# Windowed attention and MLP: logits by source position, chunks of two lags, GELU in place, running maximum in PSUM

## The edit

Logits are indexed by source position: for lag group g only the first T - 8g columns are used, and the stored rows start at column 0. A chunk is two lags (v and v + 4 of a group) by both halves. The GELU writes over its input, in rings of four for each branch, which TensorE's contraction sets free. GpSimd makes all damage differences, at full width T, from a copy with the bias added (`dsub`); lag 63, outside the pair's range for the first chunk, comes from one precomputed column (`gcol`). The running maximum over groups is kept in the PSUM bank PD; sixteen small DMAs shift it in place of the weights' shift. The transposition becomes a matmul with a permutation, and all of its evictions are VectorE's.

```diff
-LPAD = 8
+LPAD = 64
-DVE_DAMAGE = (0, 12, 20, 24)
...
-ZV_RING, ZP_RING, G_RING = 2, 2, 4
+ZV_RING, ZP_RING = 4, 4
...
+        def pair_at(buf, kind, lag, dims):
+            full = pair[buf][:, 2 * T * kind:]
+            return bass.AP(pair[buf], full.offset + lag, [list(full.ap[0])] + dims)
+        def slot_rows(ring, n, size, c):
+            _, _, w, first = chunk_parts(c)
+            return ring[:, n % size, T * 2 * first:].rearrange("p (s t) -> p s t", t=T)[:, :, 0:w]
...   # SyncE: 16 shifts of the maximum, the shifts of the weights are gone
+            def shift_max(v):
+                sp.wait_ge(gmax_ready, v["batch"])
+                for f in range(2):
+                    for l in range(8):
+                        r = slice(64 * f + 8 * l, 64 * f + 8 * l + 8)
+                        sp.dma_start(t1[r, :], gmax[r, 8 - l:8 - l + T]).then_inc(shifted, 16)
...   # GpSimd
-                    wait(pool, g_ready, NACT * (it if n >= ZP_RING else it - 1) + ACT_INDEX[old] + 1)
-                    dt_ = pair[par][:, DMG, half, LPAD + t0:LPAD + T]
-                    o = zp[:, n % ZP_RING, 0:4 * w].rearrange("p (i t) -> p i t", i=4)
-                    pool.tensor_tensor(o, shifted_rows(pair[par], DMG, half, pr, w),
-                                       dt_.unsqueeze(1).to_broadcast([P, 4, w]), ALU.subtract).then_inc(zp_ready, 1)
+                    wait(pool, g_used, NACT * (it if c >= ZP_RING else it - 1) +
+                         ACT_INDEX[(DMG, (c - ZP_RING) % NCH)] + 1)
+                    n = 2 - first
+                    later = pair_at(par, DMG, 8 * g + v + 4 * first, [[4, n], [T, 2], [1, T]])
+                    now = dsub[par][:, :, :].unsqueeze(1).to_broadcast([P, n, 2, T])
+                    o = zp[:, c % ZP_RING, 2 * T * first:].rearrange("p (i f t) -> p i f t", f=2, t=T)
+                    pool.tensor_tensor(o, now, later, ALU.subtract).then_inc(zp_ready, 1)
...   # VectorE
-                    for i in range(4):
...
+                    for i in range(first, 2):
+                        lag = 8 * g + v + 4 * i
+                        ins = dve.scalar_tensor_tensor(out=z[:, i, :, 0:w], in0=pair_at(par, BOND, lag, [[T, 2], [1, w]]),
+                                                       scalar=relR[:, 63 - lag:64 - lag], in1=PA[:, :, 0:w],
+                                                       op0=ALU.add, op1=ALU.add)
...
+                def copy_d(b, buf, i):
+                    dve.wait_ge(d_copied, 2 * b + i + 1)
+                    dve.tensor_scalar(dsub[buf][:, 1 - i, :], PD[:, :], cols[:, 2:3], None,
+                                      ALU.add).then_inc(dsub_ready, 1)
...   # maximum over groups: one strided reduction by quarters becomes a running maximum
-                    dve.tensor_reduce(t1[:, P * a:P * a + P], lv[:, :, P * a:P * a + P].rearrange("p g t -> p t g"),
-                                      AX.X, ALU.max).then_inc(gmax_ready, 1)
+                        dve.tensor_tensor(PD[:, t0:], lv[:, g, 0:T - t0], PD[:, t0:], ALU.max).then_inc(run_max, 1)
...   # ScalarE
-                    bias = cols[:, 2:3] if kind == DMG else 0.0
-                    act.activation(gl[:, n % G_RING, 0:4 * w], z, ACT.Gelu, bias=bias).then_inc(g_ready, 1)
+                    z = slot_rows(ring, c, size, c)
+                    act.activation(z, z, ACT.Gelu, bias=0.0).then_inc(g_ready, 1)
...   # its evictions of the transposed weights go to VectorE; TensorE:
-                        mm = pe.transpose(w[:, P * g:P * g + P], esh[:, tt % 2, 4 * i + g, :], ident[:, :])
+                        c0 = T * (4 * i + g) + P * tt
+                        mm = pe.matmul(w[:, P * g:P * g + P], logit[buf][:, c0:c0 + P], perm[:, :], start=True, stop=True)
...   # places in the order of work
-POOL_AT = {"rstd1": V2 + 10, "norm1": V3 + 0, "rstd2": V4 + 0, "norm2": V4 + 0}
+POOL_AT = {"rstd1": V2 + 13, "norm1": V3 + 0, "rstd2": V4 + 4, "norm2": V4 + 4}
```

More of the change, by code:

```diff
@@ L236, in block_kernel @@
         g_ready = sem("g_ready")
+        gcol_ready = sem("gcol_ready")
+        dsub_ready = sem("dsub_ready")
+        run_max = sem("run_max")
         g_used = sem("g_used")
@@ L241, in block_kernel @@
         exp_done = sem("exp_done")
-        shifted = [sem(f"shifted{i}") for i in range(2)]
+        shifted = sem("shifted")
         z_written = [sem(f"z_written{i}") for i in range(TT)]
@@ L288, in chunk_parts, with pair_row @@
         def chunk_parts(c):
[L290 to L306, removed]
+            g, v = c // 4, c % 4
+            return g, v, T - 8 * g, (1 if c == 0 else 0)
+        def pair_row(buf, kind, half):
+            return pair[buf][:, T * (2 * kind + half):T * (2 * kind + half + 1)]
+        def pair_at(buf, kind, lag, dims):
[4 more added lines that the diff above has]
+            return ring[:, n % size, T * 2 * first:].rearrange("p (s t) -> p s t", t=T)[:, :, 0:w]
+        wvec = zp[0:16, 0, 0:35]
+        wposr = zp[0:16, 0, 64:80]
+        wposrep = zp[0:16, 0, 128:256]
+        relt = zp[0:16, 0, 256:320]
+        rep = zp[0:16, 0, 384:512]
+        wdt = zp[:, 1, 0:256].rearrange("p (a c) -> p a c", a=2)
+        bdg = zp[:, 2, 0:256].rearrange("p (f c) -> p f c", f=2)
         @block.sync
@@ L403, in body @@
                     v["stored"] = fixed(16 * (b + 1))
+                    v["max_transposed"] = fixed(bank_use(b, "maxT", COUNTED_BY_BLOCKS) + 1)
                     v["evicted"] = [fixed(bank_use(b, f"ev{t}b") + 1) for t in range(TT)]
-                    v["transposed"] = [fixed(bank_use(b, f"ev{t}b", COUNTED_BY_BLOCKS) + 1) for t in range(2)]
                     v["block"] = [fixed(NB * b + k - 1) for k in range(NB)]
@@ L416, in body @@
                 if att:
-                    wait(sp, band_used, v["multiplied"])
+                    if isinstance(it, int) and it == 1:
+                        sp.wait_ge(scratch_zero, 64)
                     if isinstance(it, int) and it == 1:
                         sp.wait_ge(later_zero, 1)
+                    shift_max(v)
+                    sp.wait_ge(w_ready[BANK["maxT"]], v["max_transposed"])
                     sp.dma_start(xTv[:, LAGS:LAGS + T], x_cols(this_cols)).then_inc(xv_in, 16)
[L421 to L424, removed]
+                    wait(sp, band_used, v["multiplied"])
                     scratch_write(v, 0)
-                    shift(v, pp, 2)
                     scratch_write(v, 1)
-                    shift(v, pp, 3)
                     scratch_write(v, 2)
@@ L465, in _ @@
                                     channel_multiplier=1))
[L466 to L469, removed]
+            link(pool.memset(perm[:, :], 0.0))
+            pv = perm[:, :].rearrange("p (f h l) -> p f h l", f=2, l=8)
+            link(pool.affine_select(out=pv, in_=pv, compare_op=ALU.not_equal, fill=1.0, base=0,
+                                    pattern=[[-64, 2], [-1, 8], [-8, 8]], channel_multiplier=1))
+            link(pool.memset(selm[:, :, :, :], 0.0))
+            for v in range(4):
+                sv = selm[:, :, v, 8 * v:8 * v + 8]
+                link(pool.affine_select(out=sv, in_=sv, compare_op=ALU.not_equal, fill=1.0, base=0,
+                                        pattern=[[-8, 2], [-1, 8]], channel_multiplier=1))
             link(pool.memset(m8[:, :], 1.0))
@@ L485, in _, with differences @@
             pool.memset(vpad[:, :, :, :, :], 0.0).then_inc(later_zero, 1)
-            pool.memset(logit[1][:, :], 0.0).then_inc(later_zero, 1)
             def body(it, par):
-                def differences(n, c):
-                    g, half, pr, t0, w = chunk_parts(c)
-                    if n == 0:
+                def differences(c):
+                    g, v, w, first = chunk_parts(c)
+                    if c == 0:
                         pool.wait_ge(d_copied, 2 * it + 2)
-                    old = POOL_CHUNKS[(n - ZP_RING) % NPOOL]
-                    wait(pool, g_ready, NACT * (it if n >= ZP_RING else it - 1) + ACT_INDEX[old] + 1)
-                    dt_ = pair[par][:, DMG, half, LPAD + t0:LPAD + T]
-                    o = zp[:, n % ZP_RING, 0:4 * w].rearrange("p (i t) -> p i t", i=4)
-                    pool.tensor_tensor(o, shifted_rows(pair[par], DMG, half, pr, w),
-                                       dt_.unsqueeze(1).to_broadcast([P, 4, w]), ALU.subtract).then_inc(zp_ready, 1)
+                        pool.wait_ge(dsub_ready, 2 * it + 2)
+                    wait(pool, g_used, NACT * (it if c >= ZP_RING else it - 1) +
[5 more added lines that the diff above has]
+                    pool.tensor_tensor(o, now, later, ALU.subtract).then_inc(zp_ready, 1)
                 def inverse_deviation(b, var, stats, rows, shifted_var, step_done, result, done):
@@ L522, in body @@
                 for k in range(NSLOT):
-                    if exists(it, 0) and (DMG, k) in POOL_CHUNKS:
-                        differences(POOL_CHUNKS.index((DMG, k)), k)
+                    if exists(it, 0) and k < NCH:
```

(102 more changed lines are left out.)

144 lines of the change are left out of this document (58 added, 86 removed).

## The computation

```
# 16 sequences, T = 512, 128 channels, 16 heads; disp has 16 channels per head, so 256 in two halves of 128
disp   = x @ W_disp                                   # per head, 16 wide
strain = disp[t - 63 + j] - disp[t]                   # window of 64 positions, zeros before the start
bond   = gelu(strain @ W_strain + rel_emb @ W_pos) @ W_bond
damage = sigmoid(gelu(strain @ W_dmg + b_dmg) @ W_dmg_out + b_dmg_out)
logits = bond - 10 * damage                           # positions before the start: -inf
attn   = softmax(logits over the 64 lags) @ values @ W_cproj
x = layernorm(x + attn)
x = layernorm(x + mlp(x))                             # gated, two hidden layers of 512, ternary weights
```

## Where the time went without the edit

| | before |
|---|---|
| time, median of 3 runs | 2576.61 us (2576.23 to 2578.98) |
| profiled execution, its own time / span | 2576.66 us / 2574.9 us |
| TensorE (PE) busy | 2094.9 us, 81% |
| VectorE (DVE) busy | 2017.2 us, 78% |
| ScalarE (ACT) busy | 2239.7 us, 87% |
| GpSimd (POOL) busy | 1866.5 us, 72%; 1756.9 us of it the damage differences |
| mean granted TensorE clock | 0.931 of full speed |
| chain that ended last, by engine | POOL 41%, issue 23%, PE 11%, DVE 11%, ACT 10% |

### One profiled run, no edit

How to read it: one execution, slowest core, us unless ns; L and a number is a source line. 1 busy time by engine, 2 the same in 40 slices (tenths; PEclk the granted TensorE clock), 3 DMA queues, 4 the chain that set the end, 5 groups by cost and what they waited for, 6 DMA issues and landing times.

```text
span 2574.9 us, 52479 instructions
## 1 busy us (share of the span) xinstructions
PE 2094.9 (81%) x20460; PEld 793.3 (31%) x20460; DVE 2017.2 (78%) x3002; ACT 2239.7 (87%) x1586; POOL 1866.5 (72%) x596
## 2 busy tenths in 40 slices
PE   5666767897979889897988989798898978888776
PEld 1111212242322323232332423233232323324343
DVE  6887978889697988969788896979789697977221
ACT  6999998998989999998989989898999989997311
POOL 8896877878686877868687786868778686875001
PEclk9898989999999999999999999899999999999998
DMA  3003324160422416052241605224160522416420
GB/s 132 1 9 62 83 49 96 17 120 14 91 59 50 100 22 125 5 99 51 50 101 22 123 5 99 51 50 100 22 124 5 99 51 50 96 24 121 88 53 8
DMA packets 495874, 162.53 MB, mean 63 GB/s; under 512 B 406656, under 2 KB 489728, under 8 KB 495104
## 3 DMA queue, kind: packets, MB, share of 16 engines
q1 hardware_dynamic: 495616, 158.99, 31.3%
HBM read 82.92 MB, written 42.47 MB: 49 GB/s over the span
## 4 chain that ended last, share of the span: by engine, by line
POOL 41%; issue 23%; PE 11%; DVE 11%; ACT 10%; SPq 2%; DMA 2%; POOLq 0%; ACTq 0%; DVEq 0%
POOL zp L497 39%; ACT gl L779 7%; DVE zv L601 6%; PE W L1021 5%; SPq L355 2%; PE LD L928 1%; PE LB L928 1%; PE W L1008 1%; DMA band<-band_scratch 1%; POOL res L504 1%; DVE t L633 1%; DVE logit L646 1%; ACT logit L794 1%; ACT ev L803 1%; DVE t L663 1%
## 5 line engine op out<-in xcount | busy, mean ns | idle before, releaser
L497 POOL TENSOR_TENSOR zp<-pair 128x2048 f32<-128x2048 f32 (+6 forms) x448 | 1756.9, 3945 | 475.5 <-ACT gl L779 451.9
L601 DVE SCALAR_TENSOR_TENSOR zv<-pair,relR,PA 128x512 f32<-128x512 f32 (+7 forms) x2048 | 1322.9, 712 | 211.3 <-ACT gl L779 208.0
L779 ACT ACTIVATE gl<-zv 128x1856 f32<-128x1856 f32 (+7 forms) x512 | 928.0, 1812 | 73.4 <-DVE zv L601 38.4
L779 ACT ACTIVATE gl<-zp,cols 128x2048 f32<-128x2048 f32 (+6 forms) x448 | 852.2, 1902 | 18.0 <-POOL zp L497 13.4
L928 PE MATMUL LD<-gl,ctr 128*32 128x512 f32 (+7 forms) x4096 | 552.0, 614 | 164.8 <-ACT gl L779 112.4
L928 PE MATMUL LB<-gl,ctr 128*32 128x512 f32 (+7 forms) x4096 | 554.6, 615 | 102.5 <-ACT gl L779 70.0
L1021 PE MATMUL W<-hid,h2t 128*128 128x512 f32 x512 | 239.2, 607 | 20.3 <-ACT hid L828 20.3
L1021 PE MATMUL W<-hid,h1t 128*128 128x512 f32 x512 | 243.6, 617 | 2.9 <-DVE hid L689 2.9
L928 PEld LDWEIGHTS LB<-gl,ctr 128*32 128x32 f32 x4096 | 99.5, 112 | 473.9 <-issue 224.4
L928 PEld LDWEIGHTS LD<-gl,ctr 128*32 128x32 f32 x4096 | 91.6, 112 | 349.3 <-ACT gl L779 220.2
L623 DVE SCALAR_TENSOR_TENSOR logit<-th,LB 128x512 f32<-128x512 f32 x128 | 87.5, 684 | 131.0 <-PE LB L928 130.9
(11 more groups left out here) (100 smaller groups left out, 1710.6 us busy)
## 6 DMA issues: line engine op xcount, KB each, us to landing
band<-band_scratch SPq DMA_DIRECT2D x128, 512.0 KB, 5.8
esh<-logit SPq DMA_DIRECT2D x512, 64.0 KB, 2.5
band_scratch<-ev SPq DMA_DIRECT2D x64, 512.0 KB, 4.0
band_scratch<-logit SPq DMA_DIRECT2D x4, 1152.0 KB, 10.4
xTp<-in_xT SPq DMA_DIRECT2D x16, 256.0 KB, 4.1
xTv<-in_xT SPq DMA_DIRECT2D x16, 256.0 KB, 2.8
res<-in_x SPq DMA_DIRECT2D x16, 256.0 KB, 6.6
out<-res SPq DMA_DIRECT2D x16, 256.0 KB, 4.1
```

Source lines behind the costliest of these rows:

```text
L497: pool.tensor_tensor(o, shifted_rows(pair[par], DMG, half, pr, w), dt_.unsqueeze(1).to_broadcast([P, 4, w]), ALU.subtract).then_inc(zp_rea ...
L601: ins = dve.scalar_tensor_tensor(out=z[:, i, :], in0=rows[:, i, :], scalar=relR[:, 63 - lag:64 - lag], in1=PA[half][:, t0:T], op0=ALU.add, ...
L779: act.activation(gl[:, n % G_RING, 0:4 * w], z, ACT.Gelu, bias=bias).then_inc(g_ready, 1)
```

## On the chip

New time over old: 1.0343, so slower.

The changed kernel took 2666.1 us (2663.25 to 2668.35, 4 runs) against 2577.6 us: ratio 1.0343, 95% interval 1.0325 to 1.0361. It is 88.5 us slower. In the steady part a sequence lasts 157.0 us where it lasted 149.9 (both from the starts of the exponentials of sequences 3 and 13, divided by ten). Sixteen times 7.1 us would be about 114 us, an estimate: the start and the drain of the pipeline together became some 25 us shorter.

The account below looks back on a forecast made before the run. ScalarE and GpSimd together were to bound a sequence at about 141 us; 9 us less times 16 sequences takes about 140 us off, start and drain unchanged, giving 2440 us, range 2375 to 2515.

Parts of the forecast that it names:

- the start and the drain: Beginning and end of the whole run's pipeline: claimed unchanged, so only the time per sequence was to fall.
- ScalarE set the pace: Middle of the kernel: ScalarE, busy 149.66 of 160 us, sets the time of a sequence, about 150 us.
- The saving itself: ScalarE per sequence: evictions 6.6 us, damage GELU bias operand 3.1, half of two first chunks 1.9 leave; 128.4 us remain.
- TensorE keep nearly its work: TensorE per sequence: about 129 us, standing near 94%, so some of its waits show.
- Its share of 94%: TensorE's predicted busy share after the change, with about 129 us of work a sequence.
- GpSimd rise to between 126 and 140 us: GpSimd per sequence: 31.5 full-width chunks instead of 28, plus 6.9 us normalisation; 126 to 140 us, from 117.
- rings of four slots, freed by TensorE: Chunk slots of each branch: four slots, freed by TensorE and not ScalarE, should hold most waits away.
- The rival forecast: Chunks cost 4.2 us, GpSimd leads and still awaits VectorE's variances: 154 us a sequence, about 2640 us; chance of slower 0.09.

## Review

### Why the prediction was wrong

The forecast was 2440 us, 137 us faster; the changed kernel took 2666.1 us, 88.5 us slower. Two things have to be explained: the loss that came, and the gain that did not.

The main cause of the loss, in one number: with TensorE's added work taken out and nothing else changed, the changed kernel took 2603.65 us instead of 2666.1, which is 62.4 of the 88.5 us lost, for 71.9 us less of TensorE's busy time. The change replaced a transposition in transpose mode by an fp32 matmul with a permutation, which stands in the trace as two instructions a tile (143.3 us busy instead of 88.7 in all), and the broadcast of the maximum, one product a sequence before, by sixteen accumulating products (59.6 us instead of 18.2). The transpositions land where TensorE has hardly any idle time: in the last 70.3 us of a sequence it is busy 68.93. The broadcast lands ahead of that, in the chain from the maximum to the exponentials, where the next step waited 52.4 us for it, and 10.4 with this work taken out.

That is not the whole miss: without this work the kernel is still 0.9% slower than the kernel before, and 164 us above the forecast, although ScalarE has 10 us less to do in a sequence and the start and the drain, which the forecast left unchanged, became some 25 us shorter. The gain did not come because ScalarE alone did not set the pace, as the first point shows.

Point by point:

- The forecast let ScalarE set the pace, busy for 149.66 of 160 us in the steady part, the rest small gaps, so that each microsecond off it shortens the sequence. This is the first step that failed, and the one on which the forecast's gain rests. ScalarE was busy 43.55 of the first 51.40 us of a sequence, in which VectorE was busy 50.63, and in the last 69.20 us TensorE stood 1.5 us behind it. In the kernel before the change, ScalarE made lighter by 106.2 us in all (7.1 a sequence) brought 33 us instead of the 114 that a pace-setter would give. The saving itself was sized well: predicted 128.4 us a sequence, measured 129.8.
- The forecast let TensorE keep nearly its work, about 129 us a sequence. This step failed too, and turned a kernel within 1% of the old one into one 3.4% slower. TensorE went from 129.7 to 135.4 us a sequence. The forecast put the matmul in place of the transposition, and the longer broadcast, at nothing and gave no price. The trace of the kernel before held a price: there the fp32 matmuls that make the values take two instructions a tile, the transpositions one. (Its share of 94% is 129 us of a sequence of 137; of its own 141 us it would be 91%.)
- The forecast let GpSimd rise to between 126 and 140 us and share the lead at 141 us a sequence. The size was right, 137.4; the consequence was not. A sequence lasts 157 us, and GpSimd is idle for about 19 us of it. Four chunks taken off GpSimd, those that VectorE had made before, changed nothing (2664.25 us) while TensorE was heavy, and were worth 22.3 us once it was light (2581.38 us, the time before the change). In the kernel before, the same four chunks moved from VectorE to GpSimd, with nothing else changed, cost 53 us (2633.33 against 2580.71), nearly all of it where a sequence begins.
- The forecast let rings of four slots, freed by TensorE, hold most waits away. They did: GpSimd's wait for a free slot fell from 451.9 to 111.7 us. But the kernel became no faster by it, and most of what is left lies in the last stretch of a sequence, where TensorE is full. A larger ring was not tried.
- The rival forecast, about 2640 us with GpSimd standing 14 us a sequence before the variances, had nearly the time, but in part by luck. Its 14 us are the total of 225.7 us divided by 16, and that total holds a wait of 61 us outside the steady part, where it was 2.8 us a sequence. After the change that wait was gone from the steady part, and GpSimd stood 7.1 us a sequence at the same boundary, before the first normalisation. Taking this new wait away brought no gain (2699.26 us); a side effect of that cut, VectorE's longer residual addition, may account for up to 25 of the 33 us it cost.

The page "Perfetto Trace Analysis" of the Trainium skill says, under "Optimization Strategy", that a kernel can have several regimes with a different most-contended engine in each. The changed kernel's stretches agree: GpSimd has 49.54 of the first 51.80 us and 35.02 of the next 35.10, then TensorE 68.93 of 70.30. Under "Identifying the Most-Contended Engine" it takes VectorE, ScalarE and GpSimd by occupancy and TensorE by other measures, and says to improve the engine of highest occupancy first. Over the whole span before the change that was ScalarE with 87%, and a lighter ScalarE was worth little here.

What remains open: with TensorE's added work and GpSimd's four chunks both taken out, 84.7 of the 88.5 us are gone; but no run leaves TensorE's transpositions and its broadcast out one by one, and why the first third of a sequence takes 50 to 55 us in every variant, even with VectorE and GpSimd both lighter, none settled.

### What to carry to other kernels

Cut the steady period into stretches before pricing a change, and ask in each which engine has no idle time. Such an engine is a candidate for the limit and not yet the limit; take work off it and measure. TensorE, full in the last stretch, passed that test: 2.7 us of its work taken out there shortened the stretch by 2.5 us. GpSimd, full in the middle stretch, did not: with its work there cut from 34.4 to 30.8 us the stretch stayed at 34.5 us, and it became shorter when TensorE alone was made lighter (35.10 to 32.70 us). An engine that is busy for 94% of the steady period, as ScalarE was, can give back less than a third of what is taken off it (33 of 114 us). When an operation changes its kind, price it by its count of instructions in the trace and not by its shape.

### What had not been expected of the hardware

- VectorE's addition of two tiles of 512 columns in SBUF took 0.693 us while GpSimd stood still, and 2.75 us (median) with the wait before GpSimd's next work taken away, so that GpSimd ran its subtraction of two SBUF tiles at that moment. All twelve additions that began 1.6 to 1.8 us into such a subtraction ended 0.55 us after it did; the four that met none took 0.69 us. The page "SBUF — State Buffer" of the Trainium skill, under "Who interferes with whom", says that a VectorE instruction with two SBUF inputs contends with a GpSimd instruction that reads SBUF, and one of the two blocks; these durations agree.
- GpSimd's subtraction of 2048 elements came in two prices, by the chunk's number modulo four: about 3.82 us for 1 and 2, about 4.57 us for 3 and 0, throughout. Ring slot and lag offset go together here, so which of them does it was not separated.
